# Decoder layer on eight cores: batch 0 scored in fp32 row strips, masks added in 64-row tiles, score maxima taken per half batch

### Which function is being tuned?

```python
x = x + phazor_conv(layernorm(x))          # causal complex scan + carry, D = 128
qh, kh, vh = heads(layernorm(x) @ Wq.T + bq, ctx @ Wk.T + bk, ctx @ Wv.T + bv)   # 16 heads of 8
scores = einsum('bhqd,bhkd->bhqk', qh, kh) / sqrt(8)
scores = where(mask[:, None] == 0, -1e9, scores)      # mask: (32, 128, 128) int32
x = x + (softmax(scores) @ vh) @ Wo.T + bo
x = x + fp4_linear(silu(fp4_linear(ln(x), w_gate)) * fp4_linear(ln(x), w_up), w_down)
# x, ctx: (32, 128, 128) fp32; w_gate, w_up: (352, 128); fp4 in blocks of 16 along the last dim
```

### What does the change do?

Batch 0 no longer goes through bf16 parts and gathers. Its queries and keys are projected so that each of four 32-row strips holds four heads, POOL multiplies them by a 0/1 selector into K4 and Q4 (four copies, each with one head's rows kept), and one fp32 matmul of 32 rows and 512 columns scores four heads. The parts, gathers and clears cover batches 1 to 3 only; the queries of each of these batches are gathered separately. Masks of batches 1 to 3 are added by pairs of 64-row matmuls with 256 columns, from the mask and from its transpose, which PE makes. The maxima are negated, turned and copied per half batch (eight times instead of four). The biases are loaded in the right order by three small DMAs instead of by matmuls, Wo is loaded with its rows reordered, and the mask is loaded ahead of the feed-forward weights. The order of work is new on every engine; in the feed-forward, PSUM banks are assigned anew.

```diff
             load(LATE_SB[:], late, late_in)
+            load(BQK[:], late.rearrange("(m i) c -> i m c", i=G)[:, :, 4 * D:4 * D + 2], bias_in)
+            load_wo(0)
+            load(BQKH[:], late.rearrange("(m e) c -> e m c", e=2)[:, :, 4 * D:4 * D + 2], bias_in)
             load(CTXT[:], ctx, ctx_in)
+            load(MI[:], mask, mask_in)
             load(WF[:], wf, wf_in)
-            load(MI[:], mask, mask_in)
             gather_k(0)
             gather_k(3)
             gather_k(5)
             gather_k(1)
             gather_k(4)
             gather_k(2)
-            gather_q(0, 0)
-            gather_q(0, 1)
-            gather_q(0, 3)
-            gather_q(0, 5)
...
+            def by_head(dst, src, src_ready, done):
+
+                pool.wait_ge(src_ready, 1)
+                pool.wait_ge(sel_ready, 1)
+                pool.tensor_tensor(dst[:], src[:].unsqueeze(1).broadcast_to([P, G, S]),
+                                   SEL[:].unsqueeze(2).broadcast_to([P, G, S]), ALU.mult).then_inc(done, 1)
+
...
             clear_q()
             clear_v(0)
+            clear_m()
             clear_v(1)
             power1(0)
+            ones_v()
             power1(1)
             carry_decay()
             power1(2)
+            power2(0)
+            mask_bias(0)
+            spread_k()
+            power2(1)
             power1(3)
-            power2(0)
-            power2(1)
-            gather_q0(2)
-            gather_q0(4)
-            ones_v()
-            power2(2)
-            mask_bias(0)
-            power2(3)
-            weights(0, 0)
             mask_bias(1)
-            clear_m()
-            weights(0, 1)
             mask_bias(2)
             mask_bias(3)
+            spread_q()
+            power2(2)
+            weights(0, 0)
+            weights(1, 0)
+            power2(3)
+            weights(1, 1)
...
+            def first_keys():
                 act.wait_ge(k_done, 1)
-                act.wait_ge(bias_ready, 1)
-                act.activation(KPARTS[:, 0, :], k_ps, ACT.Identity, bias=bk).then_inc(kp1_ready, 1)
+                act.wait_ge(bias_in, 32)
+                act.activation(KN[:], k0_ps, ACT.Identity, bias=bk).then_inc(kn_ready, 1)
+
+            def keys(part):
+                if part == 0:
+                    act.wait_ge(k_done, 2)
+                    act.wait_ge(bias_in, 32)
+                else:
+                    act.wait_ge(k_less, part)
+                act.activation(KPARTS[:, part, :], k_ps, ACT.Identity, bias=bkh).then_inc(kp_ready, 1)
...
+            def take_masks(n):
+
+                first, end = ((0, 1), (1, B))[n]
+                act.wait_ge(mbT_done, n + 1)
+                act.activation(MBT[:, first * S:end * S], mbT_ps[:, first * S:end * S], ACT.Identity)\
+                    .then_inc(mbt_ready, 1)
...
             def maxima(b, r):

                 dve.wait_ge(s_done, 2 * b + r + 1)
-                dve.tensor_reduce(NM[b][:].rearrange("p (e r j) -> p r e j", e=2, r=2)[:, r],
+                dve.tensor_reduce(NM[b][:].rearrange("p (i j) -> p i j", j=G)[:, 2 * r:2 * r + 2],
                                   pair[:].rearrange("p e (j k) -> p e j k", j=G),
                                   AX_X, ALU.max).then_inc(max_done, 1)

-            def max_first(b):
-                dve.wait_ge(max_done, 2 * (b + 1))
-                if b == 0:
+            def by_strip(b, r, c0):
+                return MS[:, b, r].rearrange("p (i c) -> p i c", c=STRIP)[
+                    :, 2 * r:2 * r + 2, c0:c0 + G] if b == 0 else MS[:, b, r].rearrange(
+                    "p (i c) -> p i c", c=TILE)[:, :, c0:c0 + G]
+
...
+            def max_first(b, r):
+                dve.wait_ge(max_done, 2 * b + r + 1)
+                if b == 0 and r == 0:
                     dve.wait_ge(ms_clear, 1)
-                dve.tensor_scalar(MS[:, b, :, 0, 0:HL], by_bank(NM[b]), -1.0, None, ALU.mult).then_inc(m1_ready, 1)
-
-            def max_second(b):
-                dve.wait_ge(m1_ready, b + 1)
-                dve.scalar_tensor_tensor(MS[:, b, :, 1, 0:HL], by_bank(NM[b]), -1.0, MS[:, b, :, 0, 0:HL],
+                dve.tensor_scalar(by_strip(b, r, 0), by_bank(b, r), -1.0, None, ALU.mult).then_inc(m1_ready, 1)
+
+            def max_second(b, r):
+                dve.wait_ge(m1_ready, 2 * b + r + 1)
+                dve.scalar_tensor_tensor(by_strip(b, r, G), by_bank(b, r), -1.0, by_strip(b, r, 0),
                                          ALU.mult, ALU.subtract).then_inc(m2_ready, 1)
...
+            def by_strip(dst, w, src):
+
+                for i in range(G):
+                    mm = pe.matmul(dst[strip(i), :], w[:, i:P:G], src, start=True, stop=True,
+                                   skip_group_check=True, tile_position=(0, STRIP * i))
...
+            def turn_masks(n):
+                first, end = ((0, 1), (1, B))[n]
+                pe.wait_ge(mb_ready, end)
+                pe.wait_ge(ib_ready, 1)
+                pe.wait_ge(kn_ready, 1)
+                if n >= 1:
+                    pe.wait_ge(mbt_ready, n)
+                for b in range(first, end):
+                    mm = pe.transpose(mbT_ps[:, row(b)], MB[:, row(b)], IB[:])
+                mm.then_inc(mbT_done, 1)
...
+            def mask_keys(n, turn):
+
+                b = n // 2
+                if turn == 0:
+                    pe.wait_ge(mbt_ready, 1 if b == 0 else 2)
+                    pe.wait_ge(max_done, n)
+                else:
+                    pe.wait_ge(half_keys, n)
+                for e in range(2):
+                    at = half((e + turn + 1) % 2)
+                    mm = pe.matmul(by_key(bank[e])[:, :, at], MBT[at, row(b)],
+                                   IB[at, at].unsqueeze(1).broadcast_to([P // 2, G, P // 2]),
+                                   start=(turn == 0), stop=False, skip_group_check=True)
+                if turn == 0:
+                    mm.then_inc(half_keys, 1)
+
+            def mask_queries(n, turn):
+
+                b = (n - 1) // 2
+                if turn == 0:
+                    if n == 1:
+                        pe.wait_ge(mbt_ready, 2)
+                    else:
+                        pe.wait_ge(exp_done, 2 * (n - 1))
+                else:
+                    pe.wait_ge(half_queries, n)
+                for e in range(2):
+                    at = half((e + turn + 1) % 2)
+                    mm = pe.matmul(by_key(bank[2 + e])[:, :, at], MB[at, row(b)],
+                                   IB[at, at].unsqueeze(1).broadcast_to([P // 2, G, P // 2]),
+                                   start=(turn == 0), stop=False, skip_group_check=True)
+                if turn == 0:
+                    mm.then_inc(half_queries, 1)
+
+            def first_score(r):
+                for e in range(2):
+                    at = strip(2 * r + e)
+                    mm = pe.matmul(bank[e][:], QN[at, :], K4[at].rearrange("p j k -> p (j k)"),
+                                   start=False, stop=True, skip_group_check=True)
+                mm.then_inc(s_done, 1)
+
+            def first_score_T(r):
+                for e in range(2):
+                    at = strip(2 * r + e)
+                    pe.matmul(bank[2 + e][:], KN[at, :], Q4[at].rearrange("p j q -> p (j q)"),
+                              start=False, stop=False, skip_group_check=True)
+
+            def first_scores(n):
                 if n == 0:
-                    pe.wait_ge(kp3_ready, 1)
-                    pe.wait_ge(v_ready, 2)
-                    pe.wait_ge(ib_ready, 1)
-                    pe.wait_ge(ks_in, 16 * PAIRS)
+                    pe.wait_ge(qn_ready, 1)
+                    pe.wait_ge(k4_ready, 1)
+                else:
+                    pe.wait_ge(q4_ready, 1)
+                if n < 2:
+                    first_score(n)
+                if n > 0:
+                    first_score_T(n - 1)
+
+            def score(b, r):
                 if r == 0:
-                    pe.wait_ge(mb_ready, b + 1)
-                for i, (first, _) in enumerate(Q_GATHERS):
-                    if r == 0 and b == first:
-                        pe.wait_ge(qs_in[i], 16 * (PAIRS if i else PAIRS - 2))
-                if n == 0:
-                    pe.wait_ge(qs_in_pool, 16 * 2)
-                if n >= 1:
-                    pe.wait_ge(max_done, n)
-                for e in range(2):
-                    pe.matmul(bank[e][:], IB[:], MB[:, row(b)].unsqueeze(1).broadcast_to([P, G, S]),
-                              start=True, stop=False, skip_group_check=True)
+                    pe.wait_ge(qs_in[b - 1], 16 * PAIRS)
+                    if b == 1:
+                        pe.wait_ge(ks_in, 16 * PAIRS)
                 for j in range(G):
                     for e in range(2):
-                        mm = pe.matmul(bank[e][:, j * S:(j + 1) * S], QS[half(e), G * r + j, row(b)],
-                                       KS[half(e), G * r + j, row(b)],
```

(283 more changed lines are left out.)

603 lines of the change are left out of this document (279 added, 324 removed).

### Where does the old version spend its time?

The page is one execution under the profiler, slowest core; times in us unless marked ns, Lnnn a source line. Parts: engine busy times, 40 slices in busy tenths (PEclk is TensorE's granted clock), DMA queues, the critical chain, the costliest instruction groups (busy, mean ns, idle before and its releaser), DMA issues.

```text
span 73.7 us, 1698 instructions; the slowest of 8 cores (70.2 to 73.7 us)
## 1 busy us (share of the span) xinstructions
PE 66.0 (89%) x585; PEld 36.8 (50%) x590; DVE 52.4 (71%) x171; ACT 42.1 (57%) x109; POOL 30.3 (41%) x50
## 2 busy tenths in 40 slices
PE   2999999999999089999999999999889899999970
PEld 1323476497333043355456667547554446656660
DVE  3889997998597215286467279698889998995510
ACT  3478055646649304465753969578539755705553
POOL 7992463069608696000049951301102427273000
PEclk9999999999999975899999999999999999999999
DMA  0979822763202232100000000000000000010102
GB/s 0 233 129 248 276 108 78 204 161 86 50 3 53 58 78 65 36 0 9 0 0 0 9 0 0 0 0 9 0 0 0 0 0 4 4 36 0 36 9 71
DMA packets 4969, 3.78 MB, mean 51 GB/s; under 512 B 1856, under 2 KB 4416, under 8 KB 4960
## 3 DMA queue, kind: packets, MB, share of 16 engines
q1 hardware_dynamic: 4752, 3.54, 18.9%
q0 software_dynamic: 64, 0.07, 0.4%
q10 hardware_dynamic: 144, 0.07, 0.3%
HBM read 1.83 MB, written 0.26 MB: 28 GB/s over the span
## 4 chain that ended last, share of the span: by engine, by line
PE 64%; ACT 11%; POOL 6%; SPq 6%; DMA 4%; issue 3%; ACTq 2%; DVE 1%; POOLq 0%; DVEq 0%
PE bank L1254 13%; SPq L291 6%; PE pair L1345 4%; DMA QS<-QPARTS 4%; PE bank L1367 4%; PE pair L1349 3%; PE bank L1461 3%; PE bank L1402 3%; PE bank L1481 3%; PE bank L1371 3%; PE bank L1383 3%; POOL QS L375 2%; POOL VZ L363 2%; PE bank L1479 2%; ACTq L70 2%
## 5 line engine op out<-in xcount | busy, mean ns | idle before, releaser
L1254 PE MATMUL bank<-filler 128*128 128x512 bf16 x61 | 19.8, 436 | 1.5 <-POOL filler L340 1.4
L950 DVE TENSOR_REDUCE NM<-pair 128x8 f32<-128x1024 f32 x8 | 9.8, 1224 | 7.7 <-PE pair L1349 7.7
L345 POOL TENSOR_TENSOR RS<-VE,neg_half 128x1 f32<-128x1 f32 x12 | 6.9, 573 | 16.0 <-DVE VE L838 15.9
L606 ACT ACTIVATE PT<-bank 128x512 f32<-128x512 f32 x16 | 8.8, 594 | 5.4 <-PE bank L1383 5.4
L1254 PEld LDWEIGHTS bank<-filler 128*128 128x128 bf16 x65 | 7.1, 113 | 6.5 <-issue 2.8
L1345 PE MATMUL pair<-MB,IB 128*128 128x512 bf16 x16 | 4.9, 385 | 2.5 <-DMA QS<-QPARTS 2.3
L406 POOL TENSOR_TENSOR q_w_sum<-q_w_norm,q_w_magic 128x384 f32<-128x384 f32 x2 | 1.8, 914 | 9.5 <-DVE q_w_magic L915 9.5
L1367 PE MATMUL bank<-IB,MB 128*128 128x512 bf16 x16 | 4.8, 381 | 0.0
L427 POOL TENSOR_TENSOR HQ<-q_h_norm,q_h_minus_scale 128x352 f32<-128x352 f32 x3 | 2.8, 930 | 3.8 <-DVE q_h_norm L1017 3.8
L1349 PEld LDWEIGHTS pair<-KS,QS 64*128 64x128 bf16 x64 | 1.9, 98 | 3.5 <-issue 3.5
L1402 PE MATMUL bank<-PT,VZ 128*32 128x128 f32 x96 | 3.5, 278 | 0.0
(11 more groups left out here) (193 smaller groups left out, 164.0 us busy)
## 6 DMA issues: line engine op xcount, KB each, us to landing
KS<-KPARTS SPq DMA_DIRECT2D x6, 128.0 KB, 2.5
WF<-wf SPq DMA_DIRECT2D x1, 560.0 KB, 6.9
QS<-QPARTS SPq DMA_DIRECT2D x6, 64.0 KB, 2.0
LATE_SB<-late SPq DMA_DIRECT2D x1, 329.5 KB, 4.9
QS<-QPARTS SPq DMA_DIRECT2D x10, 32.0 KB, 2.2
CTXT<-ctx_t SPq DMA_DIRECT2D x1, 256.0 KB, 5.5
MI<-mask SPq DMA_DIRECT2D x1, 256.0 KB, 7.0
y<-OUT SPq DMA_DIRECT2D x4, 64.0 KB, 1.6
```

The costliest lines, as they stand in the source:

```text
L345: pool.tensor_tensor(rs[b][:], ve[b][:], neg_half[:], ALU.pow).then_inc(rs_done, 1)
L606: act.activation(PT[b % 2][r][e][:], bank[2 + e][:], ACT.Exp, scale=SCALE).then_inc(exp_done, 1)
L950: dve.tensor_reduce(NM[b][:].rearrange("p (e r j) -> p r e j", e=2, r=2)[:, r], pair[:].rearrange("p e (j k) -> p e j k", j=G), AX_X, ALU. ...
L1254: pe.matmul(spare[:], filler[:, 0:P], filler[:], start=True, stop=True)
```

### How fast was the old version?

| | |
|---|---|
| timed runs (3) | 76.27 us median, 74.22 to 77.17 |
| span of the execution in the profile, on its slowest core | 73.7 us (cores 70.2 to 73.7) |
| PE matmul busy | 66.0 us (89%), of it zeros of `keep_warm` 19.8 us |
| DVE busy | 52.4 us (71%) |
| ACT busy | 42.1 us (57%) |
| POOL busy | 30.3 us (41%) |
| chain that ended last, by engine | PE 64%, ACT 11%, POOL 6%, SPq 6%, DMA 4%, issue 3% |

### What did the forecast say?

The prediction took PE, working through its written order, to bound the kernel where the change acts. Its terms, 1.5 + 1.4 + 1.8 - 1.0 - 0.5 = 3.2 us off 76.27 us, gave 73.1 us, range 70.3 to 77.0.

### Faster or slower?

Run time went down by 6.0%.

The changed kernel takes 71.21 us in the median (69.91 to 72.81) against 76.72 us of the kernel before on the same chip: a ratio of 0.940, with a 95% interval of 0.922 to 0.958. The medians count every execution; the ratio and its interval are taken over the faster of two states in which executions fall, some per cent apart. A second measurement gave 70.75 us against 74.27 us. The forecast was 73.1 us.

A forecast was written before the change was run, and what follows sets the result against it.

The forecast's parts named there:

- The wait for gathered queries goes, 1.5 us: Between the first half batches of scores, most of PE's 2.33 us standstill until gathered queries land would go: 1.5 us gained.
- Half of the 2.8 us of lost clock goes, 1.4 us: After that wait, the slowest core's reduced clock, ending it 2.8 us late, would be about half recovered: 1.4 us gained.
- Cheaper masks, 3.6 us less PE work, half of it counted: 1.8 us: In the scores, twelve mask matmul pairs of 0.6 us would take half, saving PE 3.6 us; 1.8 us counted.
- Four fp32 sweeps, 4.4 us in place of 1.6 us, charged with 1.0 us: Batch 0's scores: four fp32 sweeps of 1.1 us replace 1.6 us of bf16 work, mostly where PE waited; 1.0 us lost.
- Four more turns of maxima, 0.5 us: In the scores, four more turns of maxima with their copies would cost another 0.5 us.
- The matmuls of zeros fill waits and count nothing: Between the halves, PE's matmuls of zeros, 1.0 us for two, would mostly go but only fill waits: counted as nothing.
- DVE's fuller feed-forward may give the rest back: Feed-forward: part of the strongest way to end slower, with delayed loads and batch 1 waiting, 78 us; slower by over 2% 0.18.

### Why was the prediction right in its direction and size, and wrong in two of its terms?

**The main cause.** Batch 0 is scored from fp32 copies without waiting for gathers, on a full-clock core 3.5 us earlier (15.8 instead of 19.3 us). The new order uses this to run batch 0's output, and its feed-forward, inside the scores of the later batches (gate and up at 42.1 instead of 48.9 us), where DVE had idle time, as it waited there for PE's scores: DVE does 40.3 instead of 35.7 us of work ahead of 46.9 us, and 13.5 instead of 16.8 us behind. The scores end only 0.9 us earlier, but the whole ends 4.3 us earlier on full-clock cores (median 70.7 to 66.4 us). From batch 0's first scores to the end the core compared took 50.9 us before and 50.6 us after, so the earlier start reaches the end nearly whole. Both halves are needed. With batch 0's first scores held back to where they began before, full-clock cores took 69.1 us in the median, 2.3 to 2.7 us more than the changed kernel's, and the time was 75.5 us against 75.1 us of the kernel before; 14 of its 32 cores had a mean clock below 0.99, against 7 of 64 of the changed kernel. With batch 0's feed-forward put back behind all scores the time was 76.1 us, 3% slower than before (1 to 5%), and full-clock cores took 71.5 us; that order also made DVE wait 4.35 us, so it overstates its half.

**"The wait for gathered queries goes, 1.5 us."** This step failed. The 2.33 us wait stood on the slowest core alone; it was 1.01 us on one other core and about 0.5 us or less on the remaining six, 0.35 us on the one compared. Its size was thus that of one core in one execution. That the wait for gathered queries would be small afterwards was right: 0.20 us on the core compared. What took the term's place is the head start, which the sum did not have as a term of its own: holding the first scores back cost full-clock cores 2.2 to 2.7 us.

**"Half of the 2.8 us of lost clock goes, 1.4 us."** This step failed too. The same slow core was counted twice: it resumed the scores 2.0 us later than the core compared here, so most of the 2.8 us by which it ended behind its die's median was the wait itself. And nothing of the lost clock went: in the changed kernel's profile the slowest core has the same mean clock as before (0.976 against 0.977) and ends 70.1 us, 3.7 us behind the full-clock median; its PE stood for 2.24 us on a late early input and then ran three microseconds at 0.50, which is 1.2 GHz. In both kernels the clock of the slowest core fell right behind idle time of PE, of 2.33 us before and 2.24 us after; but with the first scores held back, PE stood 1.20 us on every core and the clock fell on three of the eight. A repeated profile had no such core (65.9 to 67.2 us), so it comes and goes with the execution. Over the executions whose cores are on record (14 and 8) 10 of 112 cores had a mean clock below 0.99 before and 7 of 64 after, and the slowest core ended 2.2 us behind the full-clock median before and 2.4 us after (medians over the executions).

**"Cheaper masks, 3.6 us less PE work, half of it counted: 1.8 us."** The mechanism was right and the size roughly so for PE's work: in the changed kernel two short turns hold PE for 0.24 us together, start to start, against 0.52 us for a pair of 128 rows, so 12 pairs save about 3.4 us. In the kernel before, with mask matmuls of only 64 rows (0.39 us a pair instead of 0.59, which leaves out half of the masking), full-clock cores took 68.5 us in the median, 2.4 us less. But in the changed kernel going back to 128-row masks cost only 0.6 to 1.0 us of span (67.4 us), and 71.4 us against 70.8 and 71.2 us in time. The term is 0.6 to 1.0 us and not 1.8; that DVE, busy 13.8 of 15 us in the later scores, takes up the rest is likely, but was not tested.

**"Four fp32 sweeps, 4.4 us in place of 1.6 us, charged with 1.0 us."** The eight matmuls (two banks for each of four sweeps) took three stretches of 1.13 us, 3.4 us: in the middle one two sweeps ran in four strips side by side. The Trainium skill, in "TensorEngine Tiling (Array Packing)", section Key Properties, says that tiles operate independently and can execute matmuls in parallel; the trace agrees, with four strips taking the same 1.13 us that two take. That makes 1.8 us more than the bf16 work, where the forecast reckoned 2.8 us. No run took the fp32 scores out alone, so what they cost in time, charged with 1.0 us, stays open.

**"Four more turns of maxima, 0.5 us."** ScalarE's copies of the turned maxima went from four, 1.1 us, to eight, 2.2 us. What they cost in time was not measured.

**"The matmuls of zeros fill waits and count nothing."** This was not tested. Between 10 and 50 us, on the core compared, 5.9 us of them fell to 0.4 us. Before the change 1.9 us of them lay between 24 and 47 us on the chain that ended last, on which PE ran without a pause; at most that much may have been time that could be saved. No run put zeros back into the scores, so their share of the gain is an open rival to the rest of the account.

**"DVE's fuller feed-forward may give the rest back."** The opposite happened. DVE's total work rose from 52.5 to 53.8 us on the core compared, but 4.6 us more of it fits ahead of 46.9 us. The forecast read DVE's 4.73 of 5 us in the feed-forward as a limit that stays; it missed that the same engine was busy 2.8 to 3.3 us of each 5 us between 25 and 40 us, and that an earlier batch 0 could fill this.

The sum of 3.2 us was thus close to the measured 3.5 to 5.5 us partly by luck: 2.9 us of the terms (the wait and the clock) belonged to one slow core, and the head start and the overlap, worth about as much, were not in it. What share of the 4.3 us falls to maxima per half batch, to the smaller gathers, to the zeros left out or to the order of the rest was not separated. The separate losses (2.2 to 2.7 us, 0.6 to 1.0 us, 5 us) need not add up to the gain, since each was taken with the other parts in place.

### What carries over to other kernels?

Before a wait on the slowest core is made a term of a sum, look for it on a core that kept its full clock; if it is small there, the size on the slowest core is not what the change can be credited with, and the time by which that core ends late already contains it. When two engines take turns as the limit, ask of a head start on one which idle time of the other it opens for later work: here the stage itself ended 0.9 us earlier and the kernel 4.3 us. An early start needs an order that uses it: here undoing either took the whole gain in time, though on full-clock cores the lost start alone took only 2.2 to 2.7 of 4.3 us.

### What did the runs show that had not been expected?

- One part had two prices: cheaper mask matmuls were worth 2.4 us of span in the kernel before, where PE was the limit, and 0.6 to 1.0 us in the changed one.
- Putting one batch's feed-forward behind the scores cost 5 us, twice what was expected, with 4.35 us of pure waiting of DVE in it (for the gate's ScalarE pass and for the rounding's).
- Four row strips of fp32 took no longer than two: 1.13 us for four matmuls of 32 rows and 512 columns as for two.
